# Gate rows in one piece, an earlier choice of experts for half the tokens, and two weight splits on other engines

## What was changed

The DRAM buffer of the gate rows is laid out by expert with 512 tokens in a row (2 KB), where each row was four pieces of 512 bytes; the store becomes four DMAs and each load reads one piece. The gates of tiles 0 to 3 are turned and their groups chosen in attention unit 6, and their experts in unit 7; tiles 4 and 5 are read in unit 7 and their groups chosen in the head of the expert stage. The third and fourth expert (pair 1) are split by ScalarE (high part) and VectorE (low part), where GpSimd did both. A few instructions of ScalarE and VectorE in the head change places.

```diff
@@ -316,7 +316,7 @@
         y_done = sem("y_done")
         final_done = sem("final_done")
 
-        c_rows = nc.dram_tensor("c_rows", (2, P // E, E, P), F32, kind="Internal").ap()
+        c_rows = nc.dram_tensor("c_rows", (2, E, 512), F32, kind="Internal").ap()
 
         block = es.enter_context(nc.Block())
         UB = 2 * NG
@@ -378,14 +378,15 @@
 
             def store_rows(a):
                 sp.wait_ge(c_turned, a + 1)
-                sp.dma_start(c_rows[a].rearrange("q e n -> (q e) n"),
-                             cT[:, 4 * a:4 * a + 4, :].rearrange("p t j -> p (t j)")).then_inc(s_row[a], 16)
-                sp.wait_ge(s_row[a], 16)
+                for q in range(P // E):
+                    sp.dma_start(c_rows[a, :, q * P:(q + 1) * P],
+                                 cT[E * q:E * q + E, 4 * a:4 * a + 4, :].rearrange("p t j -> p (t j)")).then_inc(s_row[a], 16)
+                sp.wait_ge(s_row[a], 16 * P // E)
 
             def load_row(i, w):
                 e, a = w % 2, w // 2
-                sp.dma_start(cb[:, e, a * 512:(a + 1) * 512].rearrange("p (q n) -> p q n", n=P),
-                             c_rows[a, :, bass.ds(2 * i + e - NSH, 1), :].rearrange("q e n -> q (e n)").partition_broadcast(P)).then_inc(s_cb[w], 16)
+                sp.dma_start(cb[:, e, a * 512:(a + 1) * 512],
+                             c_rows[a, bass.ds(2 * i + e - NSH, 1), :].rearrange("e n -> (e n)").partition_broadcast(P)).then_inc(s_cb[w], 16)
 
             sp.wait_ge(v_done, 4 * B)
             load_expert(0, 0, None)
@@ -551,10 +552,6 @@
             attention(B - 1, range(UB), True, False)
             norm_power(7, 8, 6)
 
-            pool.wait_ge(o1_done, UB * B)
-            pool.wait_ge(ln_done, 4 * T)
-            split_expert(1, 0, 2)
-            split_expert(1, 1, 3)
 
 
         @block.scalar
@@ -636,6 +633,8 @@
 
                 def gate_exps(part, n):
                     act.wait_ge(gate_done, part + 1)
+                    if part:
+                        act.wait_ge(gate_turned, 1)
                     nc.scalar.activation(gx[part][:, 0:n], ps[0:E, 6, 0:n], ACT.Exp, scale=-1.0).then_inc(gate_exp, 1)
 
                 for j in js:
@@ -738,21 +737,26 @@
                                      ps[:, 6, :].rearrange("p (k l) -> p k l", k=KD)[:, :, (t - 6) * P:(t - 5) * P],
                                      ACT.Copy).then_inc(lnT_hi, 1)
 
+            def expert_hi(i, e, r, again=True):
+                act.wait_ge(s_exp[e], 16 * (i + 1))
+                if again:
+                    act.wait_ge(y_done, 4 * i - 5 + e)
+                nc.scalar.activation(ring[r][0][:, 0, :], W[:, e, :], ACT.Copy).then_inc(wx_hi, 1)
+
             silu(0, 0)
-            high(0, 0, True)
             last_hi(6)
             silu(1, 1)
+            high(0, 0, True)
             last_hi(7)
+            expert_hi(1, 0, 2, False)
             high(1, 1, True)
             act.wait_ge(gate_done, 3)
             nc.scalar.activation(gx[1][:, 256:512], ps[0:E, 7, 0:L], ACT.Exp, scale=-1.0).then_inc(gate_exp, 1)
-            for n in (2, 3):
-                silu(n, n % 2)
-                high(n, n % 2, False)
-            def expert_hi(i, e, r):
-                act.wait_ge(s_exp[e], 16 * (i + 1))
-                act.wait_ge(y_done, 4 * i - 5 + e)
-                nc.scalar.activation(ring[r][0][:, 0, :], W[:, e, :], ACT.Copy).then_inc(wx_hi, 1)
+            silu(2, 0)
+            high(2, 0, False)
+            expert_hi(1, 1, 3, False)
+            silu(3, 1)
+            high(3, 1, False)
 
             def pair_of_experts(i, r):
                 for v in range(4):
@@ -948,8 +952,8 @@
                     pe.wait_ge(gate_exp, 3)
                     turn_gates(6, 8, 7, L)
 
+                pe.wait_ge(gate_read, 2)
                 turn_last(6)
-                pe.wait_ge(gate_read, 1)
                 up1(1, 1, 1, 2, True)
                 turn_last(7)
                 down1(0, 0, 0, start=True)
@@ -959,7 +963,7 @@
                 up1(0, 2, 2, between=gates_back)
                 down1(1, 1, 1)
                 up1(1, 3, 3)
-                pe.wait_ge(gate_read, 2)
+                pe.wait_ge(gate_read, 3)
                 down1(0, 2, 2, start=True)
                 up1(2, 4, 0, 3)
                 down1(1, 3, 3)
@@ -1114,6 +1118,7 @@
                         pe.wait_ge(gate_exp, 1)
                         pe.wait_ge(tp_lo, norm_index(2) + 1)
                         gate(6, 4 * P, 2 * P)
+                        turn_gates(0, 4, 6, 2 * P)
                     if s2:
                         turn_query(j + 2)
                     if old:
@@ -1136,7 +1141,7 @@
                     if ending and j == 6:
                         pe.wait_ge(gate_exp, 2)
                         pe.wait_ge(e1_done, 4 * UB * B)
-                        turn_gates(0, 6, 3, 0)
+                        turn_gates(4, 6, 3, 0)
                     if ending and j == 7:
                         pe.wait_ge(w_split, 1)
                         up1(0, 0, 0, first=True)
@@ -1503,11 +1508,15 @@
                         v.wait_ge(x3_done, UB * B)
                         chain(stats(6))
                         variances(6, 7)
-                        read_gates(0, 6, 1, 3, 0)
+                        read_gates(4, 6, 2, 3, 0)
+                    if j == 6 and side == 1:
+                        v.wait_ge(gate_exp, 2)
+                        read_gates(0, 4, 1, 6, 2 * P)
+                        choose_groups(0, 4)
                     if j == 7 and side == 1:
                         v.wait_ge(rstd_ready, 5)
                         normalise(6, 7)
-                        choose_groups(0, 4)
+                        choose_experts(0, 4)
 
                 for j in js:
                     u = UB * b + j
@@ -1576,7 +1585,7 @@
             def expert_rest(i, e, r):
                 x = 2 * i + e
                 v.wait_ge(w_split, x)
-                v.wait_ge(wx_hi, x - 3)
+                v.wait_ge(wx_hi, x - 1)
                 rest(cut(ring[r], every, 0, every), W[:, e, :]).then_inc(w_split, 1)
 
             def half(i, w):
@@ -1599,22 +1608,25 @@
             v.wait_ge(x3_done, B * UB + 1)
             chain(stats(7))
             variances(7, 8)
+            last_rest(6)
             multiply(0, 0)
-            last_rest(6)
             v.wait_ge(rstd_ready, 6)
             normalise(7, 8)
             act_rest(0, 0)
             multiply(1, 1)
             last_rest(7)
             act_rest(1, 1)
-            choose_experts(0, 4)
+            expert_rest(1, 0, 2)
+            choose_groups(4, 6)
             multiply(2, 0)
-            read_gates(6, 8, 2, 7, L)
+            read_gates(6, 8, 3, 7, L)
             act_rest(2, 0)
-            choose_groups(4, 8)
+            choose_groups(6, 8)
             multiply(3, 1)
+            expert_rest(1, 1, 3)
             act_rest(3, 1)
             choose_experts(4, 8)
+
             def pair_of_experts(i, r):
                 for w in range(4):
                     half(i, w)
```

## What the kernel has to compute

```python
def _gate(xf, gate_w):
    scores = jax.nn.sigmoid(xf @ gate_w.T)                 # (1024, 32)
    gs = scores.reshape(-1, G, E // G)                     # 8 groups of 4
    group_scores = gs.max(axis=-1)
    _, gidx = jax.lax.top_k(group_scores, TOPK_G)          # 4 groups
    gmask = jnp.any(jnp.arange(G)[None, None, :] == gidx[:, :, None], axis=1)
    masked = jnp.where(gmask[:, :, None], gs, -jnp.inf).reshape(-1, E)
    _, idx = jax.lax.top_k(masked, TOPK)                   # 6 experts
    w = jnp.take_along_axis(scores, idx, axis=1)
    w = w / jnp.sum(w, axis=-1, keepdims=True) * ROUTE_SCALE
    return (w, idx)
...
c = jnp.zeros((T, E), xf.dtype).at[jnp.arange(T)[:, None], idx].add(w)
g = jnp.einsum('td,eid->tei', xf, w11)
u = jnp.einsum('td,eid->tei', xf, w33)
act = jax.nn.silu(g) * u
y = jnp.einsum('tei,te,edi->td', act, c, w22)
shared = jax.nn.silu(xf @ sw1.T) * (xf @ sw3.T) @ sw2.T
return (y + shared).reshape(x.shape)
```

## Baseline

| what | value |
|---|---|
| median of 3 runs | 881.17 us (880.26 to 881.63) |
| profiled execution, its own time | 880.07 us |
| its span in the profile | 878.4 us |
| TensorE matmul busy | 747.9 us (85%) |
| VectorE busy | 605.7 us (69%) |
| ScalarE busy | 412.9 us (47%) |
| GpSimd busy | 317.9 us (36%) |
| DMA, mean over the span | 51 GB/s |

### Profiler output for the unedited kernel

The page is one execution under the profiler, slowest core; times in us unless marked ns, Lnnn a source line. Parts: engine busy times, 40 slices in busy tenths (PEclk is TensorE's granted clock), DMA queues, the critical chain, the costliest instruction groups (busy, mean ns, idle before and its releaser), DMA issues.

```text
span 878.4 us, 11996 instructions
## 1 busy us (share of the span) xinstructions
PE 747.9 (85%) x3764; PEld 585.5 (67%) x3764; DVE 605.7 (69%) x1122; ACT 412.9 (47%) x815; POOL 317.9 (36%) x360
## 2 busy tenths in 40 slices
PE   2705648489989999899998999897899999999997
PEld 2502323367767777668776687675688888888886
DVE  4896962656696677967689688676566666566565
ACT  1203323256755667556676566541344334333432
POOL 3054202565594557946578475550000000000000
PEclk9765868699999999999999999999999999999999
DMA  7412000000000000000000100002654444645541
GB/s 261 151 48 96 1 0 24 1 1 1 1 0 1 13 0 0 0 12 0 0 0 0 36 1 1 19 19 67 112 141 105 119 111 106 116 114 107 117 87 54
DMA packets 49595, 44.88 MB, mean 51 GB/s; under 512 B 2656, under 2 KB 42400, under 8 KB 49312
## 3 DMA queue, kind: packets, MB, share of 16 engines
q1 hardware_dynamic: 48032, 43.98, 20.1%
q10 hardware_dynamic: 1536, 0.56, 0.2%
HBM read 43.35 MB, written 1.18 MB: 51 GB/s over the span
## 4 chain that ended last, share of the span: by engine, by line
PE 61%; DVE 23%; issue 5%; ACT 4%; DMA 3%; SPq 1%; POOL 1%; DVEq 0%; ACTq 0%
PE ps L784 13%; PE ps L786 13%; PE ps L785 12%; PE ps L998 3%; PE ps L936 3%; PE ps L938 3%; PE ps L937 3%; PE ps L1010 3%; DVE nmx L1405 3%; PE ps L1068 3%; DVE paT_lo L1315 2%; PE ps L1044 2%; DMA w2f<-in_w2T 1%; DVE qf L1482 1%; ACT qraw L705 1%
## 5 line engine op out<-in xcount | busy, mean ns | idle before, releaser
L784 PE MATMUL ps<-lnT_hi,W_hi 128*128 128x512 f32 x272 | 106.3, 391 | 0.0
L785 PE MATMUL ps<-lnT_lo,W_hi 128*128 128x512 f32 x272 | 106.1, 390 | 0.0
L786 PE MATMUL ps<-lnT_hi,W_lo 128*128 128x512 f32 x272 | 106.0, 390 | 0.0
L523 POOL TENSOR_TENSOR pa<-pa,rin 128x384 f32<-128x384 f32 (+1 forms) x64 | 62.4, 976 | 120.1 <-DVE rin L1423 120.0
L733 ACT ACTIVATE aT_hi<-aT 128x512 fp32r<-128x512 f32 x68 | 43.0, 632 | 125.1 <-DVE aT L1348 125.1
L628 ACT ACTIVATE pa<-ps,nbq,qsc 128x384 f32<-128x384 f32 (+1 forms) x128 | 91.8, 729 | 5.4 <-DVE nbq L1412 5.4
L622 ACT ACTIVATE paT_hi<-ps 128x512 fp32r<-128x512 f32 x112 | 62.6, 597 | 66.2 <-PE ps L1068 66.0
L1315 DVE TENSOR_TENSOR paT_lo<-ps,paT_hi 128x512 fp32r<-128x512 f32 x112 | 73.3, 679 | 18.7 <-ACT paT_hi L622 18.7
L1315 DVE TENSOR_TENSOR aT_lo<-aT,aT_hi 128x512 fp32r<-128x512 f32 x68 | 47.1, 692 | 47.5 <-ACT aT_hi L733 47.5
L1587 DVE TENSOR_TENSOR hT<-hT,cb 128x512 f32<-128x512 f32 x64 | 44.2, 691 | 45.4 <-ACT hT L727 37.6
L1405 DVE TENSOR_REDUCE nmx<-ps 128x2 f32<-128x768 f32 (+1 forms) x64 | 69.2, 1081 | 1.6 <-PE ps L1059 1.6
(11 more groups left out here) (239 smaller groups left out, 1872.8 us busy)
## 6 DMA issues: line engine op xcount, KB each, us to landing
cb<-c_rows SPq DMA_DIRECT2D x64, 256.0 KB, 8.8
kst<-in_experts SPq DMA_DIRECT2D x34, 384.0 KB, 5.7
stag<-in_wq SPq DMA_DIRECT2D x2, 1024.0 KB, 8.3
stag<-in_wo SPq DMA_DIRECT2D x2, 1024.0 KB, 5.5
X<-in_x SPq DMA_DIRECT2D x4, 256.0 KB, 4.7
ctxT<-in_ctxT_in SPq DMA_DIRECT2D x1, 1024.0 KB, 12.8
ctx_sb<-in_ctx_in SPq DMA_DIRECT2D x1, 1024.0 KB, 15.6
ctB<-in_ctxT_in SPq DMA_DIRECT2D x4, 256.0 KB, 2.7
```

The costliest lines, as they stand in the source:

```text
L523: nc.gpsimd.tensor_tensor(pa[:, s, i, 0:n], pa[:, s, i, 0:n], rin[:, s, i:i + 1].to_broadcast([P, n]), ALU.mult).then_inc(pn_done, 1)
L784: mm(out, lhs[0], rhs[0], start=start, stop=False)
L785: mm(out, lhs[0], rhs[1], start=False, stop=False)
L786: return mm(out, lhs[1], rhs[0], start=False, stop=stop)
```

## On the chip

The edit saved 1.3% of the run time.

| | before | after |
|---|---|---|
| median, us | 881.4 (880.26 to 882.61, 4 runs) | 870.41 (870.05 to 871.01, 4 runs) |
| profiled execution, its own time, us | 880.07 | 870.35 |
| its span, us | 878.4 | 868.5 |

The ratio is 0.9874, 95% interval 0.9856 to 0.9892: 11.0 us by the medians, 9.9 us by the two spans. The forecast was 873.8 us with a range from 870.5 to 878 us; the measured time lies 0.09 us under the range.

A forecast was written before the change was run, and what follows sets the result against it. TensorE was taken to bound the main stretch, so earlier gains carry through one to one. Starting the 623.45 us matmul at about 615 to 616 us gains 7 to 8 us, giving 873.8 us, range 870.5 to 878 us.

The forecast's parts named there:

- TensorE bounds the main stretch: Experts, 640 to 860 us: TensorE busy for all 220.00 us, so gains or losses before it carry to the end one to one.
- Store and broadcast of the second half's rows get short: Gate rows of tiles 4 to 7, ahead of the experts' main stretch: store and broadcast take 7 to 9 us instead of 15.8.
- GpSimd slows the choice for tiles 0 to 3: Choice at 587.85 to 594.53 us: its first two steps ran while GpSimd split the third and fourth expert; afterwards GpSimd is away.
- The second choice ends at about 604 us: Choice for tiles 4 to 7 on VectorE: ends hardly sooner than 604.67 us, as VectorE gets two splits of about 1 us each.
- The earlier choice costs about 2 us in the last attention unit: VectorE's 3.7 us choice now sits before the last output of attention and delays that by about 2 us.
- The matmul of 623.45 us: Matmul behind the second broadcast: starts at about 615 to 616 us, bound by VectorE's own order, gaining 7 to 8 us.
- the arrival of the rows: Gate rows of tiles 4 to 7, after store and broadcast: there at about 612 us.
- the wait that ended last: Chain from the second choice through 8.21 us of store and 7.58 us of broadcast, then VectorE, to the matmul at 623.45 us.

## Review

### Why the prediction was right or wrong

**The main cause of the measured outcome** is the end of a jam in the DMA queue. In the kernel before, two broadcasts of gate rows in pieces of 512 bytes and two expert loads were issued within 2 us. The broadcasts took 7.7 and 14.2 us to land, the expert loads 14.6 and 15.0 us, and the next small store of gate rows 8.21 us. TensorE stood still for 4.66 us and again for 1.00 us, and lost about 1.6 us more at a lower clock in between. The layout with 2 KB pieces, made alone, took the time from 882.23 to 874.2 us (ratio 0.9916, 0.9884 to 0.9948), the expert loads to 5.2 and 5.7 us, and both gaps out of the trace. The whole change took 881.4 to 870.41 us.

In the profiled executions the stretch from the first gate matmul of tiles 4 and 5 to the end was 311.7 us before, 303.8 us with the layout alone and 302.6 us with the whole change. The 1.2 us between the last two are a gain less a price. The gain is GpSimd no longer holding VectorE up: with only the two weight splits given back to GpSimd the stretch was 2.2 us longer and the time 872.44 us. The price is the earlier choice: with only that undone the stretch was 1.4 us shorter.

- *TensorE bounds the main stretch, so whatever is gained before it reaches the end one to one.* Right. The third expert's down-projection on tiles 4 to 7 starts 9.66 us sooner and the span ends 9.9 us sooner (0.82 us of both was there before the change's first instruction); from 640 to 850 us TensorE is busy for all 210.00 us.
- *Store and broadcast of the second half's rows get short, as the queue ahead of them is clear.* Right in kind, but the two got shorter than it said: 7 to 9 us in place of 15.8 us, and rows at about 612 us. The store was issued at 602.79 us, the broadcast 2.84 us later, and it landed after 3.3 us, 6.1 us in all. VectorE used the rows at 609.19 us without waiting.
- *GpSimd slows the choice for tiles 0 to 3, and is out of the way after the change.* Right. The first two steps of the choice took 1.82 and 1.50 us beside GpSimd, and 0.18 and 0.29 us now. With the splits given back to GpSimd, another VectorE instruction took 1.77 us in place of 0.69 us.
- *The second choice ends at about 604 us, hardly sooner.* Off by 1.2 us: it ended at 602.76 us, and 0.82 us of that is the lead that this execution had before. The two splits on VectorE, 0.95 us each, fell partly into time in which it waited for TensorE anyway (1.35 and 0.40 us).
- *The earlier choice costs about 2 us in the last attention unit.* Right in size: about 2.1 us up to the first down-projection of the experts, of it 1.28 us already in the unit before, where the choice of groups holds up the probabilities. With only the earlier choice undone, the stretch from the gate matmul of tiles 4 and 5 to that down-projection was 2.7 us shorter (18.67 against 21.36 us). This price was set against a gain that the other parts bring without it: with all but the choice the time was 869.86 us (ratio 0.9862, 0.9829 to 0.9895), no slower than with it.
- *The matmul of 623.45 us would then start at 615 to 616 us, bound by the order of VectorE's own work, a gain of 7 to 8 us.* This is the step that failed. The matmul started at 613.79 us with no wait ahead of it: from 605.50 us on TensorE's own work is the bound, not VectorE's order. The term that was mis-sized is the arrival of the rows, 609.19 us at the latest where the forecast had 612 us. Of these 2.8 us, 1.2 us are the earlier end of the choice and the rest the shorter way of the rows. The gain at this matmul was 9.66 us, and 8.8 us without the 0.82 us that this execution was ahead already, against 7 to 8 us.
- The forecast also followed only the wait that ended last and took a gain from that. The larger gap, 4.66 us that the fifth expert's weights ended, was not on its list, though the sum is not short by that, as both gaps lie ahead of the same matmul.
- That step is only a part of the 3.4 us between the forecast and the measured time, which lies 0.09 us outside the range. The 0.82 us are another part. About 1.3 us more are not in the two traces: their own times are 9.7 us apart (880.07 and 870.35 us), the medians 11.0 us. The four runs of before spread from 880.26 to 882.61 us, so this part is left unexplained.

### What to carry to other kernels

Look at what else sits in a DMA queue when a short transfer on the critical path is issued: shorter queues (longer contiguous pieces) and an earlier issue are substitutes, so price each with the other in place, or their gains are counted twice. Here the earlier choice alone shortened the stretch to the end by 4.1 us, and with the long pieces and the splits in place it made it 1.4 us longer. When a wait is removed, sum TensorE's own work from the last point where it is sure to be busy; that is the bound, not the order of an engine that was late only because of the wait. An engine in program order can be stopped by work that nobody needs yet (here the fifth expert's weights ahead of the fourth expert's gates), and moving an instruction away from a busy neighbour may only hand the collision to the next one.

### What the runs showed of the hardware

- A broadcast of 256 KB to 128 partitions landed after 7.8 us (and a second beside it after 10.9 us) in pieces of 512 bytes, with the next transfer issued 4.8 us behind the first, and after 3.2 and 3.5 us in pieces of 2 KB. From the kernel before to the changed one the median over all broadcasts went from 8.8 to 3.5 us, that of the expert loads, whose own layout is unchanged, from 5.7 to 3.0 us, and the packets from 49,595 to 25,117. The Trainium skill, page "DMA: Bandwidth & Descriptors", section "Why small descriptors are slow (HBM only)", counts about 3 cycles of overhead for each packet on top of one for each 32 bytes; an estimate from that page is 19/16 against 67/64, or 13% more time for the short pieces. The direction agrees with this case; the size doesn't (7.8 against 3.2 us), and the measurement decides.
- GpSimd and VectorE held each other up. VectorE's step of 0.17 us took 1.82 us, to 589.67 us, and GpSimd's instruction that had begun before it ended at 589.64 us. That instruction had itself begun beside a VectorE one, at 587.35 us, and took 2.29 us, where the same split took 1.84 us at 591.14 us. A VectorE instruction that reads PSUM ran beside GpSimd at its usual 0.67 us. The Trainium skill, page "SBUF — State Buffer", section "SBUF: two separate sides", calls the ports that the two share an exclusive lock, held for the whole instruction by whichever starts first; the trace agrees.
- After the gap of 4.66 us TensorE's matmuls came 0.43 us apart, eight of them, where they come 0.23 us apart at a granted clock of 1.00; it was 0.83 between 610 and 620 us, a mix of the levels 1.2 and 2.4 GHz. That is about 1.6 us on top of the gap (8 times 0.2 us). With the two weight splits left to GpSimd the same followed a gap of 1.71 us, but gaps of 1.84 us in the kernel before and 1.87 us with the layout alone had matmuls 0.23 us apart behind them, so the length of the gap alone does not tell; what else decides is not shown here.
